# Orders at two seams, at the beginning and at the end of a four-layer graph kernel, and layer zero's clip on VectorE

## The edit

The clip of layer zero moves from GpSimd to VectorE, behind `combine`; GpSimd scales the projected tokens ahead of the statistics' factors. At the beginning, ScalarE takes the turned weights ahead of the third group's normalization. At the seam of layers one and two the first tokens are normalized on ScalarE ahead of the copies of layer one's last group, turned and gathered ahead of the last projection, and split ahead of the last statistics; the four table splits go behind layer one's last factors. At the seam of layers two and three a small exponential is placed ahead, the second group's tokens are turned ahead of the first values, the exponentials are interleaved with the copies of the values, and VectorE makes one of the four first shifts. The last turn has an order of its own: totals ahead of attention, low half on VectorE, and idle transposes of the identity between its parts. Left out of the diff below are the lists of names and semaphores, the order of two buffers and the declaration of `warm`, a small buffer.

```diff
@@ -285,6 +285,11 @@
+        def clip(dve, g):
+            dve.wait_ge(u_ready, g * GB + GB)
+            need(dve, ex_ready, g)
+            dve.tensor_scalar(low[:], u[:], 0.0, None, ALU.min).then_inc(low_ready, 1)
+
...
@@ -511,8 +516,8 @@
             take_hw(0, 0)
+            take_weights()
             norm(2, 0)
-            take_weights()
             over_groups(act, body, peel=4, end=G - 1)
...
@@ -524,14 +529,10 @@
             def body(g, p):
-                pool.wait_ge(u_ready, g * GB + GB)
-                need(pool, ex_ready, g)
-                settle(pool, c.settled_pool)
-                pool.tensor_scalar(low[:], u[:], 0.0, None, ALU.min).then_inc(low_ready, 1)
+                if exists(g + 1):
+                    scale_hw(g + 1, 1 - p)
                 if exists(g + AHEAD):
                     norm_factors(pool, c, norm_in, g + AHEAD)
-                if exists(g + 1):
-                    scale_hw(g + 1, 1 - p)
                 if isinstance(g, int) and g == 2:
...
@@ -598,6 +599,7 @@
                 combine(dve, g, p)
+                clip(dve, g)
                 if exists(g + AHEAD):
...
@@ -704,6 +706,11 @@
                     normed(g + 2, p)
+                if isinstance(g, int) and g == G - 2:
+                    act.wait_ge(norm.factors_ready, 1)
+                    for b in range(GB):
+                        act.activation(gat.nat[:, b, :], c.x[:, b, :], ACT.Relu, bias=c.nmr[:, b:b + 1],
+                                       scale=c.rstd[:, b:b + 1]).then_inc(gat.h0_ready, 1)
                 if exists(g + 1):
...
@@ -714,20 +721,14 @@
-            act.wait_ge(norm.factors_ready, 1)
-            for b in range(GB):
-                act.activation(gat.nat[:, b, :], c.x[:, b, :], ACT.Relu, bias=c.nmr[:, b:b + 1],
-                               scale=c.rstd[:, b:b + 1]).then_inc(gat.h0_ready, 1)
-
...
                 act.activation(gat.hT_s[0][0][:, k, :], pY[0][k][:], ACT.Copy).then_inc(gat.hT_hi_ready, 1)
-            for k in range(C):
                 act.activation(gat.hT[0][:, k, :], pY[0][k][:], ACT.Copy).then_inc(gat.hT0_ready, 1)
...
                 act.wait_ge(gat.a_ready, k + 1)
-                act.activation(gat.aT[0][:, k, :], pZ[0][k][:], ACT.Copy).then_inc(gat.a_hi_ready, 1)
+                act.activation(gat.aT[0][:, k, :], pY[1][k][:], ACT.Copy).then_inc(gat.a_hi_ready, 1)
...
@@ -736,13 +737,13 @@
                     norm_factors(pool, c, behind.norm, G - 3 + g // 2)
-                if isinstance(g, int) and g >= G - 4:
-                    behind.straight_lows(pool, g - G + 4)
                 if not isinstance(g, int) or g > 0:
...
             norm_factors(pool, c, norm, G - 1)
+            for n in range(4):
+                behind.straight_lows(pool, n)
...
@@ -787,19 +788,20 @@
             behind.attend(pe, G - 1, 1)
-            over_groups(pe, body)
+            over_groups(pe, body, end=G - 1)
...
                 last.then_inc(gat.t_ready, 1)
-            pe.wait_ge(x_ready, (G - 1) * 2)
+            pe.wait_ge(y_lo_ready, G * C)
             for k in range(C):
                 for b in range(GB):
-                    last = pe.matmul(pZ[0][k][:, b * N:b * N + N], gat.nat[:, b, k * 128:k * 128 + 128], c.adjT[:],
+                    last = pe.matmul(pY[1][k][:, b * N:b * N + N], gat.nat[:, b, k * 128:k * 128 + 128], c.adjT[:],
                                      start=True, stop=True)
                 last.then_inc(gat.a_ready, 1)
+            project(G - 1, 1)
...
@@ -808,9 +810,24 @@
+            def first_lows():
+                for k in range(C):
+                    dve.wait_ge(gat.hT_hi_ready, k + 1)
+                    dve.wait_ge(gat.hT0_ready, k + 1)
+                    dve.tensor_tensor(gat.hT_s[0][1][:, k, :], pY[0][k][:], gat.hT_s[0][0][:, k, :].bitcast(F32),
+                                      ALU.subtract).then_inc(gat.hT_lo_ready, 1)
+
+            def gathered_lows():
+                for k in range(C):
+                    dve.wait_ge(gat.a_hi_ready, k + 1)
+                    dve.tensor_tensor(gat.aT[1][:, k, :], pY[1][k][:], gat.aT[0][:, k, :].bitcast(F32), ALU.subtract
+                                      ).then_inc(gat.a_lo_ready, 1)
+
...
                     take_y(g + 1, 1 - p)
+                else:
+                    first_lows()
                 if isinstance(g, int) and g == 2:
...
@@ -820,6 +837,8 @@
                     dve.tensor_tensor(xk, pZ[p][k][:], xk, ALU.add).then_inc(x_ready, 1)
+                if not exists(g + 1):
+                    gathered_lows()
                 dve.wait_ge(x_ready, g * 2 + 2)
...
@@ -831,17 +850,8 @@
             behind.combine(dve, G - 1, 1)
+            behind.clip(dve, G - 1)
             over_groups(dve, body, peel=4)
-
-            for k in range(C):
-                dve.wait_ge(gat.hT_hi_ready, k + 1)
-                dve.wait_ge(gat.hT0_ready, k + 1)
-                dve.tensor_tensor(gat.hT_s[0][1][:, k, :], pY[0][k][:], gat.hT_s[0][0][:, k, :].bitcast(F32),
-                                  ALU.subtract).then_inc(gat.hT_lo_ready, 1)
-            for k in range(C):
-                dve.wait_ge(gat.a_hi_ready, k + 1)
-                dve.tensor_tensor(gat.aT[1][:, k, :], pZ[0][k][:], gat.aT[0][:, k, :].bitcast(F32), ALU.subtract
-                                  ).then_inc(gat.a_lo_ready, 1)
...
@@ -1299,6 +1309,10 @@
+        def spread_bank(U):
+
+            return pS[3] if isinstance(U, int) and U == 2 * G - 1 else pT[0]
+
...
@@ -1309,7 +1323,7 @@
                 if banks is pT:
-                    pe.wait_ge(v_taken, 2)
+                    pe.wait_ge(behind.hv_tanh, G * STEPS * C)
                 else:
...
@@ -1339,10 +1353,10 @@
-                pe.wait_ge(behind.hv_tanh, G * STEPS * C)
                 for half in range(2):
+                    pe.wait_ge(masked, half + 1)
                     for b in (2 * half, 2 * half + 1):
-                        last = project_values(pe, pT[half], c.wv, first_hT, b)
+                        last = project_values(pe, pS[half], c.wv, first_hT, b)
                     last.then_inc(v_ready, 1)
...
@@ -1410,16 +1424,39 @@
+                bank = spread_bank(U)
                 pe.wait_ge(wide_ready, U + 1)
...
                         at, m = (k * UB + b) * N, b * C + k
-                        last = pe.transpose(pT[0][:, at:at + N], wide[:, m].rearrange("p r d -> p (r d)"), c.ident[:])
+                        last = pe.transpose(bank[:, at:at + N], wide[:, m].rearrange("p r d -> p (r d)"), c.ident[:])
                 last.then_inc(turned, 1)
+
+            def keep_running(count):
+
+                for _ in range(count):
+                    pe.transpose(pS[2][:, 0:N], c.ident[:], c.ident[:])
+
+            def last_turn(g, e):
+                U = 2 * g + e
+                pe.wait_ge(masked, U * HR + HR)
+                keep_running(10)
+                probabilities(U, e, (0, 1))
+                keep_running(6)
+                probabilities(U, e, (2,))
+                keep_running(4)
+                probabilities(U, e, (3,))
+                project_outputs(U - 1)
+                spread_totals(U)
+                attend(g, e)
+                keep_running(18)
...
                 nxt = coming(g, e)
+                if not nxt:
+                    last_turn(g, e)
+                    return
                 probabilities(U, e, (0, 1))
...
@@ -1439,8 +1476,8 @@
             scores(0, 0)
+            turn_tokens(1)
             first_values()
-            turn_tokens(1)
             pe.wait_ge(hT_hi_ready, 2 * C)
...
@@ -1475,9 +1512,9 @@
-            def take_probabilities(U):
+            def take_probabilities(U, heads=range(HR)):
                 need(act, pv_ready, U)
-                for r in range(HR):
+                for r in heads:
                     act.wait_ge(pt_ready, U * HR + r + 1)
...
@@ -1496,7 +1533,7 @@
                 need(act, o_ready, U)
-                act.activation(spread[:], pT[0][:], ACT.Copy).then_inc(spread_ready, 1)
+                act.activation(spread[:], spread_bank(U)[:], ACT.Copy).then_inc(spread_ready, 1)
...
@@ -1506,8 +1543,13 @@
                 nxt = coming(g, e)
-                take_probabilities(U)
-                widen_totals(U)
+                if nxt:
+                    take_probabilities(U)
+                    widen_totals(U)
+                else:
+                    take_probabilities(U, (0, 1))
+                    widen_totals(U)
+                    take_probabilities(U, (2, 3))
                 if exists(g + 2):
...
@@ -1530,12 +1572,16 @@
-            for half in range(2):
-                act.wait_ge(v_ready, half + 1)
-                take_value(act, c, pT[half], half).then_inc(v_taken, 1)
+            act.activation(c.warm[:, 0:1], c.eps[:, 0:1], ACT.Exp)
             norm(1, range(GB))
             take_tokens(1)
-            exponentials(0, 0, range(HR))
+            exponentials(0, 0, (0,))
+            take_values(0, 0)
```

(40 more changed lines are left out.)

## The program it belongs to

```python
h = relu(layernorm(x)); x = x + L0(h)   # graph attention
h = relu(layernorm(x)); x = x + L1(h)   # gather and one projection
h = relu(layernorm(x)); x = x + L2(h)   # gated unit, three steps
h = relu(layernorm(x)); x = x + L3(h)   # masked attention, 8 heads

# L0
h = x @ W; s1 = h @ a1; s2 = h @ a2
e = leaky_relu(s1[:, :, None] + s2[:, None, :], 0.2) * adj
out = elu(softmax(e) @ h + beta * h)
# L1
out = (adj @ x) @ weight + bias
# L2, three times
a = adj @ h; av = concat(a, a)
z = sigmoid(av @ w3.T + w3_b + h @ u3.T + u3_b)
r = sigmoid(av @ w4.T + w4_b + h @ u3.T + u3_b)
hv = tanh(av @ w5.T + w5_b + (r * h) @ u5.T + u5_b)
h = (1 - z) * h + z * hv
# L3
scores = q @ k.T / sqrt(32) + (1 - adj) * -1e9
out = (softmax(scores) @ v) @ Wo + bo
```

## Where the time went without the edit

| what | value |
|---|---|
| median of three runs | 1454.56 us (1454.18 to 1456.26) |
| the profiled execution | 1456.1 us, its span 1454.3 us |
| TensorE busy | 1405.3 us (97%) |
| VectorE, ScalarE, GpSimd busy | 1071.9, 977.8, 473.8 us |
| layer zero after its beginning | 42 to 195 us of the span |
| layer two | about 285 to 1082 us |
| a 128x1024 tensor-tensor pass on VectorE (line 1193) | 1234 ns on average |
| the output projection of the last turn but one, on the chain of waits | 1.43 us for 12 passes |

### Its profile

One profiled execution on the slowest core, in us unless ns is written; L12 is line 12 of the kernel. 1 busy time (PEld: TensorE's weight loads), 2 busy tenths in 40 slices (PEclk: granted clock), 3 DMA queues, 4 the chain that ended last, 5 costly groups with the idle time before them and its releaser, 6 DMA issues.

```text
span 1454.3 us, 27825 instructions
## 1 busy us (share of the span) xinstructions
PE 1405.3 (97%) x9615; PEld 1195.6 (82%) x9615; DVE 1071.9 (74%) x2015; ACT 977.8 (67%) x1825; POOL 473.8 (33%) x497
## 2 busy tenths in 40 slices
PE   7999989899999999999999999999998999999997
PEld 5666689788888888888888888888887888888886
DVE  4899988766666766767666667657668898898895
ACT  5888876456656565656656556656557888888884
POOL 2689988700000100100000001001015656656654
PEclk8999999999999999999999999999998999999998
DMA  9100000000000000000000000000000000000000
GB/s 325 24 0 0 0 1 0 1 1 0 1 0 1 0 0 0 0 0 0 0 0 0 0 0 0 0 0 1 1 1 9 23 29 22 22 29 22 22 29 30
DMA packets 23087, 21.64 MB, mean 15 GB/s; under 512 B 3328, under 2 KB 22144, under 8 KB 23040
## 3 DMA queue, kind: packets, MB, share of 16 engines
q1 hardware_dynamic: 23040, 21.05, 4.4%
HBM read 12.66 MB, written 8.39 MB: 14 GB/s over the span
## 4 chain that ended last, share of the span: by engine, by line
PE 62%; issue 15%; POOL 14%; DVE 6%; ACT 3%; POOLq 0%; DVEq 0%; DMA 0%; ACTq 0%
PE l_pR L971 18%; PE l_pH L971 18%; PE l_pZ L971 9%; POOL l_logit L1545 7%; PE l_pT L1013 6%; PE l_pT L981 3%; POOL x_stream L1557 2%; PE l_pW L363 1%; POOL rstd L148 1%; POOL l_low L530 1%; PE l_pT L996 1%; DVE l_stats L127 1%; DVE x_stream L822 1%; PE l_pS L346 1%; DVE l_u L284 1%
## 5 line engine op out<-in xcount | busy, mean ns | idle before, releaser
L145 POOL TENSOR_TENSOR l_ve<-l_mv,eps 128x4 f32<-128x4 f32 x32 | 15.9, 498 | 754.9 <-DVE l_mv L137 754.9
L1545 POOL TENSOR_TENSOR l_logit<-l_logit,l_top 128x512 f32<-128x512 f32 x128 | 132.0, 1043 | 68.8 <-DVE l_top L1590 59.8
L1185 DVE TENSOR_TENSOR l_aT_lo<-l_pT,l_aT_hi 128x512 fp32r<-128x512 f32 x94 | 63.6, 690 | 120.6 <-ACT l_aT_hi L1101 120.6
L1585 DVE TENSOR_TENSOR l_logit<-l_pS,mask 128x512 f32<-128x512 f32 x128 | 84.8, 683 | 43.3 <-PE l_pS L1364 43.2
L1193 DVE TENSOR_TENSOR l_d<-l_hv,l_hT 128x1024 f32<-128x1024 f32 x48 | 59.3, 1234 | 74.3 <-ACT l_hv L1111 73.9
L1111 ACT ACTIVATE l_hv<-l_pH,bh 128x512 f32<-128x512 f32 x96 | 66.2, 689 | 68.0 <-PE l_pH L971 68.0
L1117 ACT ACTIVATE l_hT_hi<-l_hT 128x512 fp32r<-128x512 f32 x64 | 39.5, 633 | 103.3 <-DVE l_hT L1201 103.3
L1488 ACT ACTIVATE l_prob<-l_logit 128x512 f32<-128x512 f32 x128 | 80.3, 630 | 28.2 <-POOL l_logit L1545 24.8
L1013 PEld LDWEIGHTS l_pT<-adjT,l_nat 128*128 128x128 f32 x752 | 90.0, 191 | 5.4 <-issue 2.9
L1101 ACT ACTIVATE l_aT_hi<-l_pT 128x512 fp32r<-128x512 f32 x94 | 54.2, 593 | 59.4 <-PE l_pT L1013 59.4
L1013 PE MATMUL l_pT<-adjT,l_nat 128*128 128x128 f32 x752 | 92.0, 275 | 0.0
(11 more groups left out here) (257 smaller groups left out, 4572.1 us busy)
## 6 DMA issues: line engine op xcount, KB each, us to landing
x_stream<-in_x SPq DMA_DIRECT2D x16, 512.0 KB, 8.7
out<-x_stream SPq DMA_DIRECT2D x32, 256.0 KB, 2.1
l_raw_w<-in_L_gnn_w_w SPq DMA_DIRECT2D x3, 512.0 KB, 7.7
l_raw_u<-in_L_gnn_u_w SPq DMA_DIRECT2D x2, 256.0 KB, 7.8
l_u<-in_L_gnn_a SPq DMA_DIRECT2D x1, 256.0 KB, 4.3
W<-in_L_gnn_W SPq DMA_DIRECT2D x1, 256.0 KB, 4.8
l_L_gnn_weight<-in_L_gnn_weight SPq DMA_DIRECT2D x1, 256.0 KB, 9.0
l_L_gnn_Wq<-in_L_gnn_Wq SPq DMA_DIRECT2D x1, 256.0 KB, 7.5
```

Of the source, the lines that this page charges most:

```text
L1185: dve.tensor_tensor(aT[1][:, k, :], pT[k][:], aT[0][:, k, :].bitcast(F32), ALU.subtract).then_inc(a_lo_ready, 1)
L1545: pool.tensor_tensor(logit[:, r], logit[:, r], bcast(top[:, r], N), ALU.subtract).then_inc(shifted, 1)
L1585: dve.tensor_tensor(logit[:, r], pS[r][:].rearrange("p (m n) -> p m n", n=N), bcast_mid(c.mask[:], M), ALU.add).then_inc(masked, 1)
```

## Measured

Faster: a run takes 1.0% less time than it did.

The changed kernel takes 1439.74 us (median of 4 runs, 1439.07 to 1440.44) against 1454.37 us (median of 4 runs, 1452.47 to 1456.26): ratio 0.9898, 95% interval 0.9887 to 0.991, 14.6 us less. The spans of the two profiled executions are 1454.3 and 1438.7 us, 15.6 us apart.

What follows compares the result with a forecast made beforehand. TensorE was taken to pace most of the kernel, with VectorE also near its limit in layer zero. The terms +2 - 2 - 8 - 3 - 5.5 summed to -16.5 us, so 1438 us, range 1430 to 1447.

Steps and rivals of the forecast that it cites:

- Layer zero, 2 us slower: Layer zero: VectorE takes GpSimd's clip at about 1.23 us a pass, using up its 0.7 us idle per group; 0 to +6 us.
- Collisions with GpSimd may give time back: Layer zero: fewer collisions with GpSimd, like the shorter way from clip to exponential, may give some time back; no separate size.
- Beginning, 2 us: Kernel start: the turned weights' split no longer waits behind a normalization, where TensorE waits 3.65 us; -2 us.
- Seam of layers one and two, 8 us: Layers one to two: most of TensorE's 5.39 us wait and slow first 24 passes comes back, plus 2 us from last groups; -8 us.
- Seam of layers two and three, 3 us: Layers two to three: tokens and the first exponentials move ahead of the values; -3 us.
- End, 5.5 us: Kernel end: last projection halves at full clock, totals ahead of attention save 1.3 us, low half on VectorE 0.6; -5.5 us.
- The strongest way to the other side: Layer zero: VectorE becomes the limit; clip's 1.23 us plus an equal collision in 16 groups, 39 us; 1475 us; chance slower 0.04.

## Afterwards

### Why the prediction was right

The likeliest time was 1438 us, and 1439.7 us was measured. The main cause of the gain is the waits of TensorE, and the falls of its clock behind them, that new orders took away at places where one layer, or the kernel, begins or ends; it is not the clip. With the orders at the seam of layers one and two put back alone, the kernel took 1445.9 us, and its own stretch of the trace was 4.65 us longer; with the end's order put back 1444.3 us, 2.27 longer; with the seam of layers two and three put back 1442.2 us, 2.72 longer; with the clip put back on GpSimd 1438.0 us. The beginning was not put back alone, and its share, 2.69 us, is from two traces only.

That the sum came this near is in part luck. These parts add up to 11.0 us (4.65, 2.27, 2.72 and 2.69, less 1.4 for the clip), where the two traced executions are 15.6 us apart and the medians 14.6. What is missing from the 15.6 is 2.46 us at the end and 0.87 us at the seam of layers two and three, where the kernel before was slower than the changed kernel with the old order put back, at a lower granted clock in the same passes (0.50 against 1.00 over eight transposes at that seam); 1.0 us in layer zero against the kernel with the clip on GpSimd; and 0.3 us left over at the seam of layers one and two. The kernel before, unchanged, took between 1451.7 us (mean granted clock 0.987) and 1456.7 us (0.982) from run to run, and its traced execution, at 0.982, is one of the long ones.

Point by point, as the forecast put each term:

- **Layer zero, 2 us slower.** The size was near, but the reason, that the clip uses up VectorE's idle time, is not what the traces show: from 42 to 195 us VectorE was busy 143.46 us instead of 143.15. Layer zero became 2.85 us longer in the trace (3.85 us against a run with the clip on GpSimd), and 2.49 us came back only at the handover to layer one, where two clips of 2.78 us had stood on the chain. Net, the clip on VectorE cost about 1.4 us by the trace (1.1 to 2.6 against four traces with the same code there); the interval of the timed run does not tell it from nothing. The longer layer is not spread evenly: the quickest groups take 9.86 us with the clip on either engine, and the slow ones, 11.2 to 11.8 us, come in two places with the clip on VectorE, at each of which the granted clock falls (in the changed kernel to 0.83 between 70 and 80 us and between 140 and 150), and in one place, with one fall, with the clip on GpSimd. Whether the falls bring the slow groups or follow from them is not shown. The price taken for one pass, 1.23 us, was right only as a mean: a clip took 0.69 us when nothing held it, and up to 2.36 us when GpSimd's scaling of the projected tokens ran beside it, 1.20 us on average.
- **Collisions with GpSimd may give time back.** They moved. The residual pass on VectorE fell from 1.95 to 1.32 us on average and the clip took up the stall, because the scaling, now ahead of the statistics' factors, begins about when the clip does.
- **Beginning, 2 us.** The second group's scores began 2.69 us earlier; TensorE's wait was 1.71 instead of 3.65 us, and 1.71 to 1.94 in every traced kernel with the new order. The rest is probably the clock's, which over the first 20 us stood at 0.91 to 1.00 in these kernels while the scores began at 33.06 to 30.99 us. The order was not put back alone, so what it is worth by itself is not shown.
- **Seam of layers one and two, 8 us.** This is the term that was mis-sized: the run with that seam put back gives 4.65 us. (Between the two first traces the stretch gives 7.44, but 2.49 of it is the handover of layer zero, told above.) The wait ahead of layer two fell by 3.3 us and the first 24 passes no longer ran at the lower clock, at which they had taken 8.01 us instead of 5.44. But the forecast counted the table splits as simply gone from GpSimd's path. They moved behind the last factors, ended at 287.8 us and held ScalarE's copy of the reset product for 2.02 us, and TensorE waited for what stands behind that copy: layer two's first turn took 18.15 us, where its parts at the full clock sum to about 16.3. Putting only the splits back cost 0.99 us in that stretch, since it delays the last bias and brings the lower clock back.
- **Seam of layers two and three, 3 us.** 3.59 us between the two traces, and 2.72 us with that seam alone put back.
- **End, 5.5 us.** 4.73 us between the two traces. The forecast tied much of it to the clock. Without the idle transposes the end was 0.93 us longer; with the whole old order back it was 2.27 us longer in an execution whose clock fell only at the last projection. So the order carries about 1.3 us (2.27 less 0.93, if the two add up), the idle transposes about 0.9, and about 2.5 us depend on where the clock happens to fall under the old order. That is luck: the forecast took the traced execution's clock for the order's own.

The strongest way to the other side, a clip that adds its full price and a collision of the same size to each of 16 groups, had the collisions right. It failed as a sum because collisions on the clip replaced ones on the residual: from 62 to 182 us the clip's mean of 1.30 us came with 0.93 us less for the residual and 0.21 us less for the mask, 0.16 us more per group.

### What to carry to other kernels

Where a layer ends, place ahead of the last statistics whatever the next layer's first matrix product needs, and put TensorE's last independent product into the gap; read the gain from the wait there, not from busy shares. A block that is moved off one path must be followed to its next reader: the table splits left the last groups and were met again one turn later. When small edits are compared, measure from moment to moment in the traces, since the same code of one stage differed by 1.8 us between kernels. And what two traces give at a place is the order's and the clock's together: where it matters, put the old order back into the changed kernel and read the granted clock at that place in both.

### What was not expected of the hardware

**VectorE and GpSimd hold each other up for whole instructions.** The timeline of VectorE in the changed kernel, two clips of the same size:

```profile
59.74 2.32 DVE L291 TENSOR_SCALAR l_low<-l_u 128x1024 f32<-128x1024 f32 x1
...
93.60 0.69 DVE L291 TENSOR_SCALAR l_low<-l_u 128x1024 f32<-128x1024 f32 x1
```

and GpSimd's scaling beside them:

```profile
59.62 1.89 POOL L528 TENSOR_TENSOR l_bhw<-l_hw,beta 128x1024 f32<-128x1024 f32 x1 [1.43 <-ACT l_hw L456]
...
93.68 2.36 POOL L528 TENSOR_TENSOR l_bhw<-l_hw,beta 128x1024 f32<-128x1024 f32 x1 [1.63 <-ACT l_hw L456]
```

Where the scaling began 0.12 us ahead, the clip ended 0.55 us after it (62.06 against 61.51 us); where the clip began 0.08 us ahead, it took 0.69 us and the scaling 0.47 us longer. Whoever began first ran undisturbed. The Trainium skill, SBUF — State Buffer, section "Who interferes with whom", says the same: VectorE and GpSimd share a pair of ports as an exclusive lock, and the one that issues second is blocked for the whole instruction; the trace agrees, 2.32 against 0.69 us. The Trainium skill, VectorE: DVE Perf Modes, section "The perf-mode tier table", gives fp32 `tensor_scalar` out of SBUF twice the rate of `tensor_tensor`; here the clip alone took 0.69 us and a `tensor_tensor` of the same shape 1.23 us on average in layer two, 1.8 times as long, which agrees in the main.

**The granted clock under one order of work is not fixed.** With the old order at the end, the first projection of the last turn took 2.56 us in one kernel and 1.43 us in another, at the two levels of the clock, with the same instructions on TensorE there. At the seam of layers two and three the same eight transposes took 1.97 and 1.09 us, at granted clocks of 0.50 and 1.00, behind waits of 2.65 us in both. The unchanged kernel's runs spread from 1451.7 us at a mean clock of 0.987 to 1456.7 at 0.982. What decides it was not tried.

**Layer zero's length differs with the same code.** It took 148.47, 148.85, 148.86, 150.03, 150.21 and 150.26 us in six kernels whose layer zero is the same. In each of these traces the granted clock falls in two places of the stage, to 0.83 to 0.93 over 10 us, but not in the same groups. What sets it stays open.
